# Wide attention: where the stacking copies write, and which engine issues them

**Profiler page.** How to read it: one execution, slowest core, us unless ns; L and a number is a source line. 1 busy time by engine, 2 the same in 40 slices (tenths; PEclk the granted TensorE clock), 3 DMA queues, 4 the chain that set the end, 5 groups by cost and what they waited for, 6 DMA issues and landing times. The chain is left out here.

```text
span 3831.9 us, 56870 instructions
## 1 busy us (share of the span) xinstructions
PE 3353.6 (88%) x17920; PEld 2074.8 (54%) x17920; DVE 3161.5 (83%) x7242; ACT 2481.6 (65%) x4540; POOL 1258.9 (33%) x990
## 2 busy tenths in 40 slices
PE   6888888788986999999999996899799999968876
PEld 3555555566753555555555554677466666643434
DVE  7999999776865888888888886688678888659994
ACT  4888888745742666666666664467389999752325
POOL 1000000054542666666766664745200000030112
PEclk8999999989997999999999998999899999988888
DMA  4222221213446776776776770234332222210000
GB/s 142 51 49 52 49 43 25 28 60 104 140 138 83 92 92 86 92 92 87 91 90 88 91 89 10 72 134 139 124 73 48 49 29 46 39 29 0 1 1 22
DMA packets 206418, 265.29 MB, mean 69 GB/s; under 512 B 95860, under 2 KB 107445, under 8 KB 205994
## 3 DMA queue, kind: packets, MB, share of 16 engines
q1 hardware_dynamic: 161258, 176.68, 23.2%
q10 hardware_dynamic: 35136, 63.98, 12.7%
q0 software_dynamic: 9728, 20.99, 1.6%
HBM read 102.77 MB, written 57.08 MB: 42 GB/s over the span
## 5 line engine op out<-in xcount | busy, mean ns | idle before, releaser
L1196 ACT ACTIVATE at_b_e<-ps 128x512 f32<-128x512 f32 x1024 | 585.7, 599 | 367.4 <-PE ps L1049 307.0
L1327 DVE TENSOR_REDUCE at_b_top<-ps 128x1 f32<-128x512 f32 x1024 | 665.7, 678 | 159.6 <-PE ps L1037 158.6
L649 ACT ACTIVATE at_a_e<-at_a_logits,at_a_neg_top 128x512 f32<-128x512 f32 x1024 | 656.1, 716 | 118.2 <-DVE at_a_neg_top L709 116.8
L922 POOL TENSOR_TENSOR at_b_e_pair<-at_b_e 128x1024 f32<-128x1024 f32 x252 | 596.0, 2385 | 322.7 <-PE ps L1075 319.9
L569 PE MATMUL ps<-at_a_in_k,at_a_in_q 96*128 96x512 f32 x1024 | 475.9, 490 | 143.5 <-DVE at_a_clipped L677 118.5
L1037 PE MATMUL ps<-at_b_k,at_b_q 96*128 96x512 f32 x1024 | 496.9, 491 | 29.2 <-DMA at_b_k<-at_b_k_hi 11.1
L1049 PE MATMUL ps<-at_b_q,at_b_k 98*128 98x512 f32 x1024 | 430.9, 424 | 15.0 <-ACT at_b_e L1196 13.7
L705 DVE CUSTOM_DVE_ANT_0 at_a_logits<-ps,at_a_in_strip 128x512 f32<-128x512 f32 x512 | 340.4, 688 | 83.9 <-PE ps L569 34.3
L514 POOL COPY at_a_v<-at_a_in_v_all 128x128 f32<-128x128 f32 x64 | 34.9, 550 | 1061.4 <-PE ps L592 1061.4
L569 PEld LDWEIGHTS ps<-at_a_in_k,at_a_in_q 96*128 96x128 f32 x1024 | 184.5, 190 | 355.6 <-DVE at_a_clipped L677 208.9
L677 DVE TENSOR_SCALAR at_a_clipped<-ps 128x512 f32<-128x512 f32 x512 | 351.1, 686 | 19.6 <-PE ps L569 18.5
(11 more groups left out here) (344 smaller groups left out, 6615.1 us busy)
## 6 DMA issues: line engine op xcount, KB each, us to landing
moe_stage<-in_moe_w SPq DMA_DIRECT2D x46, 768.0 KB, 4.3
at_b_q<-at_b_q_hi ACTq DMA_DIRECT2D x122, 256.0 KB, 5.4
at_b_k<-at_b_k_hi ACTq DMA_DIRECT2D x122, 256.0 KB, 7.6
at_b_q<-at_b_q_lo SPq DMA_DIRECT2D x62, 256.0 KB, 7.6
at_b_k<-at_b_k_lo SPq DMA_DIRECT2D x62, 256.0 KB, 8.3
slot_rows<-empty_slots SPq DMA_DIRECT2D x44, 288.0 KB, 5.5
moe_xg<-slot_rows SPq DMA_DIRECT2D x44, 288.0 KB, 4.5
at_a_in_q<-q_hi SPq DMA_DIRECT2D x128, 64.0 KB
```

What stands on the lines that cost most here:

```text
L649: act.activation(e[:, j, qb, :], logits[:, j % 2, qb, :], ACT.Exp, bias=neg_top[:, j % 2, qb:qb + 1]).then_inc(exp_done, 1)
L922: pool.tensor_tensor(e_pair[:, j, :, :], e[r][:, j, 0:2, :], e[r][:, j, 2:4, :], ALU.add).then_inc(pair_done, 1)
L1196: act.activation(e[r][:, j, b, :], g.ps[:, shifted_bank(n, b), :], ACT.Exp).then_inc(exp_done, 1)
L1327: dve.tensor_reduce(top[:, t, j, qb:qb + 1], g.ps[:, bank, :], AX_X, ALU.max).then_inc(max_done, 1)
```

**Starting point.**

| | us |
|---|---|
| median of 3 runs | 3846.51 |
| lowest and highest | 3846.03, 3848.18 |
| the profiled execution, its time | 3833.76 |
| the profiled execution, its span | 3831.9 |

**Task.**

```python
HEADS = 32
DIM_HEAD = 32
scale = DIM_HEAD ** (-0.5)
qkv = x @ w_qkv
qkv = qkv.reshape(b, n, 3, HEADS, DIM_HEAD)
qkv = jnp.transpose(qkv, (2, 0, 3, 1, 4))
q, k, v = (qkv[0], qkv[1], qkv[2])
dots = jnp.einsum('bhnd,bhmd->bhnm', q, k) * scale
attn = jax.nn.softmax(dots, axis=-1)
out = jnp.einsum('bhnm,bhmd->bhnd', attn, v)
out = jnp.transpose(out, (0, 2, 1, 3)).reshape(b, n, HEADS * DIM_HEAD)
out = out @ w_out + b_out
mu = jnp.mean(out, axis=-1, keepdims=True)
var = jnp.mean((out - mu) ** 2, axis=-1, keepdims=True)
out = (out - mu) / jnp.sqrt(var + EPS) * ln_gamma + ln_beta
```

**Patch.** The three terms of a stack are interleaved: term t of row d lies in partition 3d + t, and no longer in 32t + d. Both stacks have the same order, so the matmul sums the same products. All six copies of a group are issued from the sync engine, the three of q once q_lo is there, the three of k once k_lo is there and after the `topsT` copies. ScalarE, which issued the four copies of high parts as soon as these were there, from the fourth group on, issues none.

```diff
@@ sync engine: load_q and load_k
                     wait(sp, st_ready, 16 * (n - 4))
                     settle(sp, sp_settled)
                     sp.wait_ge(q_lo_done, n)
-                    rows = ((0, hi), (32, hi), (64, lo)) if n in range(1, FIRST + 1) else ((64, lo),)
-                    for row, src in rows:
-                        sp.dma_start(q4[n % RQ][row:row + 32].bitcast(F32), src.bitcast(F32)).then_inc(loaded[n % RQ], 16)
+                    terms = ((0, hi), (1, hi), (2, lo))
+                    for term, src in terms:
+                        sp.dma_start(q4[n % RQ][term:KROWS:3].bitcast(F32), src.bitcast(F32)).then_inc(loaded[n % RQ], 16)
 
                 def load_k(n):
                     hi, lo = halves(n)[2:4]
                     sp.wait_ge(k_lo_done, n)
-                    rows = ((0, hi), (32, lo), (64, hi)) if n in range(1, FIRST + 1) else ((32, lo),)
-                    for row, src in rows:
-                        sp.dma_start(k4[n % RQ][row:row + 32].bitcast(F32), src.bitcast(F32)).then_inc(loaded[n % RQ], 16)
+                    terms = ((0, hi), (1, lo), (2, hi))
+                    for term, src in terms:
+                        sp.dma_start(k4[n % RQ][term:KROWS:3].bitcast(F32), src.bitcast(F32)).then_inc(loaded[n % RQ], 16)
@@ ScalarE
-                def load_high(st, stacks, hi, done, places):
-
-                    n = st.n(0)
-                    act.wait_ge(done, n)
-                    wait(act, st_ready, 16 * (n - 4))
-                    for row in places:
-                        act.dma_start(stacks[n % RQ][row:row + 32].bitcast(F32), hi[:].bitcast(F32)
-                                      ).then_inc(loaded[n % RQ], 16)
-
...
                             if (j, b) == (0, 0) and goes_on(st):
                                 high(st, PROJ_BANK, q_ready, q_hi, scale, q_hi_done)
-                            if (j, b) == (0, 1) and goes_on(st):
-                                load_high(st, q4, q_hi, q_hi_done, (0, 32))
                             if (j, b) == (0, 1) and st.has(2):
                                 high_tops(st)
-                            if (j, b) == (1, 0) and goes_on(st):
-                                load_high(st, k4, k_hi, k_hi_done, (0, 64))
                             if (j, b) == (0, 3) and goes_on(st):
                                 high(st, PROJ_BANK, k_ready, k_hi, 1.0, k_hi_done)
```

**After the run.** Change in run time: +0.82%.

The changed kernel takes 3879.5 us (median of 7 runs, 3865.6 to 3897.4) against 3846.5 us (7 runs, 3843.0 to 3851.7): ratio 1.0082, 95% interval 1.0059 to 1.0106. It is slower by 33 us, and its runs spread over 32 us where those of before spread over 9. The profiled execution took 3897.42 us, span 3895.5 us. It is the slowest of the seven, and the trace of the kernel before (3833.76 us) is of one faster than all seven of its runs: the two traces lie 63.6 us apart where the medians lie 33 us apart, so what is counted in them overstates the loss of a typical run.

What follows compares the result with a forecast made beforehand. No engine was saturated alone; the next group's stacking copies land just in time for its first scores. 61 groups x 0.9 = 55 us, less 5, on 3846.5 gave about 3897 us; predicted 3895, range 3828 to 3960.

Steps and rivals of the forecast that it cites:

- ScalarE's freed time is worth a little, 5 us: Wide attention's steady stage: four issues per group, 2.4 us, leave ScalarE's stream, counted as 5 us gained in all.
- the stack of k is complete 1.2 us later in each group: Wide attention: the last k copy issues 1.2 us after k_lo's did, costing 0.9 us in 61 groups, 55 us.
- The 0.3 us that the prediction took off as slack: Wide attention, k stack: 0.3 us of the 1.2 us delay is slack in most groups, leaving 0.9 us per group.
- with k_lo's 8.3 us to landing: Wide attention, k copies: the last k copy takes k_lo's 8.3 us to land, so the stack completes 1.2 us later.
- the spread could shorten the landing: Rival, stacking copies: every third partition lands in some 5 us, not 8.3, giving about 3830 us; chance of faster 0.23.

**Why the prediction had the direction right and the cause wrong.**

The forecast was 50 us slower, by later copies of k; the kernel became 33 us slower, by something else. That the direction and the range held was luck.

**The main cause of the loss is a collision of two adds that the change sets free; the prediction did not have it.** Before, ScalarE spent 1.22 us on issuing two of q's copies ahead of its copy of the row maxima. GpSimd, which adds the exponentials in pairs, waited for that copy (0.86 us in one group), and in this gap VectorE did its first quad add (the sum of two pair sums, `e_pair[:, j, 0] + e_pair[:, j, 1]`), in 0.63 us. With the issues gone GpSimd runs straight on into two pair adds of 2.36 us each, and where it is first, VectorE's add, which has two operands in SBUF as GpSimd's has, ends only behind one or both of them: up to 5.16 us for 0.68. The 252 quad adds of the stage grew from 194.7 to 278.9 us, and TensorE then waited up to 2.9 us at once for the row maxima, which VectorE takes (51.7 us from 1300 to 2300 us, where it was 7.5). Three measurements show that this is the cause. In the kernel before, putting ScalarE's copy of the maxima ahead of its issues, with all DMA left as it was, cost 49 us (3894.2 us against 3845.0 beside it). In the changed kernel, one added wait of GpSimd for that quad add took 48 us away (3879.5 to 3831.7 us). The same wait in the kernel before changed nothing (ratio 1.0005, 0.9995 to 1.0014).

**That ScalarE's freed time is worth a little, 5 us, was the failed step.** It was priced as idle time that someone could use, from a row that showed issue before the exponentials. But the delay was doing work: it kept two engines apart that nothing else ordered. The row on the exponentials did not show it; the row of GpSimd's wait for ScalarE's copy of the maxima did, since it says what starts when this delay goes. In the kernel before, from 1300 to 2300 us (total us, times, longest):

```profile
POOL at_b_tops L907 <- ACT at_b_tops L1184: 42.6, 56, 1.7
```

**That the stack of k is complete 1.2 us later in each group, at a cost of 55 us, did not happen in the changed kernel.** The last copy of k was issued 1.3 us after the first, nearly as said, but it landed in 3.7 us where k_lo had taken 8.3, and no wait for a copy is left in the steady part. With blocks of 32 partitions, all copies from the sync engine and the collision taken out, the wait was there in 48 of 54 groups, 1.0 us each, and the kernel took 3887.7 us, 41 us over the kernel before. So the term, 55 us, was sized fairly well and belonged to half of the change. The 0.3 us that the prediction took off as slack stands in no row: 0.3 us is the longest wait for k_lo in the kernel before. The failed step is "with k_lo's 8.3 us to landing": a landing time of the old destinations was carried over to new ones.

**That the spread could shorten the landing was named, and it held, but the time it would lead to was wrong.** The prediction gave about 3830 us for that case, by 5 us of landing and ScalarE's freed time, though its own terms, 5 us of freed time and 4.7 us of waits, make about 3837. The copies landed in 3.7 us and the kernel took 3879.5: the condition held and the time did not follow, since the freed time brought the collision. Spread destinations alone, with ScalarE's issues kept, took 3823.4 us (ratio 0.9950, 0.9932 to 0.9968). Of these 21.6 us, by the traces, 4.7 are steady waits, and 16.4 are waits of TensorE at the start of the stage, where the copies of the first three groups go out together. The prediction looked at the steady part only.

The Trainium skill, "SBUF — State Buffer", section "Door 1: The DMA port swizzle", has partitions 0 to 31 and 32 to 63 on the same 8 of 16 DMA ports and 64 to 95 on the other 8, so that a block of 32 reaches 8 and every third of 96 reaches all 16. By that rule, packets should go faster, and the traces agree in direction: the DMA share from 1700 to 1900 us is 0.38 for 92 GB/s with the spread and 0.70 for 90 GB/s without it. No run here tells the ports from another property of the stride.

The same page of the Trainium skill, section "SBUF: two separate sides", says that VectorE, with two operands in SBUF, and GpSimd, reading SBUF, take turns at a pair of ports for whole instructions, whichever starts first. The trace agrees in both directions, but for one thing: VectorE's quad add, started 0.08 us behind GpSimd's, took 5.16 us, which is through two of GpSimd's instructions and not one; and GpSimd's small subtraction, 0.22 us by itself, has a median of 0.67 us in the changed kernel, where it often meets the quad add.

**The sum of what was measured.** Spread destinations: 21.6 us less. Moving the issues to the sync engine on top of them: 56.1 us more (3823.4 to 3879.5), of which the added wait takes 47.8 away. The 8.3 us left are not settled. The stage itself is as long in both (1121.3 and 1120.1 us in the profiled executions), and 6.0 of the 8.5 us between these two executions lie ahead of the wide attention, where the change has no part: GpSimd's first memset of the k stacks starts at 1168.3 and at 1162.3 us. The collision and the late copies do not add up: with blocks of 32 the collision brought 13 us on top of the late copies (3887.7 to 3901.0), with the spread 48. How VectorE's delays hide in TensorE's waits for copies was not followed up.

**The spread of the runs** (3865.6 to 3897.4 us) goes with a race. In the changed kernel some groups have a quad add of 0.63 us at this place and others one of 2.8 or 5.2 us, and in the groups looked at the two starts lie within 0.1 us of each other. With GpSimd's added wait the runs lay within 8.2 us (3825.4 to 3833.5). How many groups collide in the faster runs of the changed kernel is not shown, as only the slowest has a trace.

**TensorE's clock adds to the loss, behind these waits.** In one group of the changed kernel TensorE stood idle for 2.94 us:

```profile
2003.32 0.61 PE L1037 MATMUL ps<-at_b_k,at_b_q 96*128 96x512 f32 x1 [2.94 <-DVE at_b_top L1314]
...
2004.29 3.23 PE L1060 MATMUL ps<-at_b_e,at_b_v 128*32 128x512 f32 x16
```

The granted clock was 1.00 from 2002.00 to 2003.30 us, 0.50 from 2004.30 to 2006.30 us, which is 1.2 of 2.4 GHz, and 1.00 again from 2007.50 us. The 16 product matmuls behind the wait took 3.23 us, against 1.92 us in other groups. Over the 1000 us from 1300 the granted clock is 0.97, where it was 1.00 before and is 1.00 with GpSimd's added wait. By an estimate from these rows, that is up to 0.03 x 1000 = 30 us of TensorE's time, beside the 44.2 us more that it waits for the row maxima in the same stretch; together they are near the 76.0 us by which this trace's stage is longer than with the added wait (1197.3 and 1121.3 us). So in this trace, the slowest run, the clock is no small part of what the collision costs. How much it takes in the other runs is not shown.

**What to carry to other kernels.**

When work leaves an engine's queue, ask what that work was holding up, not only what the freed time is worth: follow the waits for that engine (here GpSimd's for ScalarE's copy) and see what now starts early, and beside what. An order between VectorE and GpSimd on SBUF operands that rests on timing should be a wait; it cost nothing where the adds were apart already and was worth 48 us where they were not. Of all kernels here the fastest, 3823.4 us, keeps ScalarE's issues and spreads the destinations, and there nothing but timing keeps the two adds apart. And when a change has two parts, take the landing times of the new destinations for the new issues, and look at the start of a stage as well as at its steady part.

**What the runs showed of the hardware that was not expected.**

- A VectorE add of 0.68 us (128x512, both operands in SBUF) that starts 0.08 us behind two back-to-back GpSimd adds waits for both: 5.16 us. It did not get in between them, though in other groups it did (2.83 us beside two adds of 5.15 us together).
- Row maxima, which VectorE reads from PSUM, kept 0.68 us each in every kernel.
- A copy of 256 KB from SBUF to SBUF, in packets of 2 KB, lands in 3.7 to 4.5 us (medians) if it writes every third of 96 partitions and in 5.7 to 8.3 us if it writes a block of 32, from the same sources and at about the same total rate.
- Six such copies and four small ones per group of 18 us fit on one queue, the sync engine's, without a wait of TensorE in the steady part once they are spread.
- After an idle time of TensorE of 2.94 us its granted clock went to 0.50, and 16 matmuls took 3.23 us for 1.92.
